# A routed feed-forward and windowed attention on one core: the experts' products in plain float32, their weights and the projection weights loaded whole, and the routing's one-hots in batches

**Profiler page.** The page is one execution under the profiler, slowest core; times in us unless marked ns, Lnnn a source line. Parts: engine busy times, 40 slices in busy tenths (PEclk is TensorE's granted clock), DMA queues, the critical chain, the costliest instruction groups (busy, mean ns, idle before and its releaser), DMA issues.

```text
span 1369.5 us, 26474 instructions
## 1 busy us (share of the span) xinstructions
PE 1316.1 (96%) x8206; PEld 1166.5 (85%) x8207; DVE 983.6 (72%) x3030; ACT 996.5 (73%) x2697; POOL 887.3 (65%) x743
## 2 busy tenths in 40 slices
PE   3889999999999999999999999999999999999997
PEld 2468899878989898989898989898989898989996
DVE  7788677566677677767776777677767776777676
ACT  4655788787777777777777777777777777777775
POOL 1468766367766766676667666766686668667763
PEclk9899999999999999999999999999999999999999
DMA  9633777821002000100010001000100010001000
GB/s 328 230 102 107 220 220 215 175 97 46 16 1 62 21 12 1 63 20 13 1 62 24 9 1 62 24 9 1 62 24 9 1 63 28 5 5 55 20 1 32
DMA packets 54574, 83.87 MB, mean 61 GB/s; under 512 B 5552, under 2 KB 40496, under 8 KB 54448
## 3 DMA queue, kind: packets, MB, share of 16 engines
q1 hardware_dynamic: 44080, 57.10, 12.9%
q0 software_dynamic: 6912, 18.88, 5.6%
q10 hardware_dynamic: 3456, 6.29, 1.4%
HBM read 55.00 MB, written 27.26 MB: 60 GB/s over the span
## 4 chain that ended last, share of the span: by engine, by line
PE 82%; DVE 8%; DMA 3%; issue 3%; POOL 2%; ACT 2%; POOLq 0%; ACTq 0%; SPq 0%; DVEq 0%
PE bank L1110 54%; PE bank L1369 6%; PE bank L1348 6%; PE bank L1295 6%; PE bank L1370 4%; PE bank L1294 4%; DMA xs<-xn_rows,slot_cur 3%; POOL xs L472 2%; DVE oht L924 1%; DVE ohp L923 1%; DVE stats L778 1%; DVE xT L840 1%; PE bank L1247 0%; DMA xg<-in_x 0%; ACT xn L579 0%
## 5 line engine op out<-in xcount | busy, mean ns | idle before, releaser
L497 POOL TENSOR_TENSOR rot<-rot,keep 128x512 f32<-128x512 f32 x256 | 332.6, 1299 | 317.5 <-ACT rot L709 317.1
L502 POOL TENSOR_TENSOR qk<-qcos,rot 128x512 f32<-128x512 f32 x256 | 328.4, 1283 | 41.1 <-DVE qcos L1008 4.7
L1110 PE MATMUL bank<-xb,wqkv_hi 128*128 128x512 f32 x1024 | 342.9, 416 | 0.0
L1025 DVE TENSOR_SCALAR p<-p,rsum 128x128 f32<-128x128 f32 (+1 forms) x512 | 276.9, 580 | 9.0
L1016 DVE CUSTOM_DVE_ANT_0 p<-bank,keep 128x128 f32<-128x128 f32 (+1 forms) x512 | 146.0, 322 | 161.5 <-PE bank L1295 161.2
L1110 PE MATMUL bank<-wo_hi,ao 128*128 128x256 f32 x1024 | 244.9, 302 | 0.9 <-DVE ao L1066 0.9
L708 ACT COPY rot<-bank 64x512 f32<-64x512 f32 x256 | 149.1, 582 | 97.6 <-PE bank L1110 96.8
L718 ACT ACTIVATE p<-p,nmax 128x128 f32<-128x128 f32 (+1 forms) x512 | 216.2, 427 | 0.7 <-DVE nmax L1016 0.4
L1110 PE MATMUL bank<-xb,wqkv_lo 128*128 128x512 f32 x512 | 201.2, 393 | 0.0
L749 ACT CAST ao<-bank 128x256 fp32r<-128x256 f32 x256 | 95.2, 372 | 126.8 <-PE bank L1370 122.3
L1008 DVE TENSOR_TENSOR qcos<-bank,keep 128x512 f32<-128x512 f32 x256 | 175.7, 686 | 4.6 <-ACT rot L709 4.2
(11 more groups left out here) (168 smaller groups left out, 2784.2 us busy)
## 6 DMA issues: line engine op xcount, KB each, us to landing
slot_rows<-yc SPq DMA_DIRECT2D x80, 128.0 KB
ffn_stage<-in_we ACTq DMA_DIRECT2D x24, 256.0 KB, 3.5
qkv_stage<-in_wqkv SPq DMA_DIRECT2D x18, 256.0 KB
xg<-in_x SPq DMA_DIRECT2D x8, 512.0 KB, 8.4
xn_rows<-xn SPq DMA_DIRECT2D x8, 512.0 KB, 5.4
xT_groups<-xT_raw SPq DMA_DIRECT2D x8, 512.0 KB, 4.1
shared_rows<-ysh SPq DMA_DIRECT2D x8, 512.0 KB, 4.2
xb_raw<-xT_groups SPq DMA_DIRECT2D x8, 512.0 KB, 5.8
```

Of the source, the lines that this page charges most:

```text
L497: nc.gpsimd.tensor_tensor(rot, rot, sin, ALU.mult).then_inc(s["d_sin"], 1)
L502: nc.gpsimd.tensor_tensor(m["qk"][head_par][par][:, :], m["qcos"][par][:, :], m["rot"][par][:, :], ALU.add).then_inc(s["d_rope"], 1)
L1025: last = ts(m["p"][par][:, cols], m["p"][par][:, cols], m["rsum"][par][:, k:k + 1], None, ALU.mult)
L1110: last = mm(dst, w[a], v[b], start=start and i == 0, stop=stop and i == 2, skip_group_check=shared_bank)
```

**Timings so far.**

- median of 3 runs: 1371.93 us (1366.72 to 1374.02)
- profiled execution: time, span: 1371.45 us, 1369.5 us
- busy: PE, PEld, DVE, ACT, POOL: 1316.1, 1166.5, 983.6, 996.5, 887.3 us
- PE busy in 0 to 60, 60 to 120, 120 to 180, 180 to 240 us: 38.1, 49.2, 56.5, 56.9 us
- first and last up product of the expert stage begin: 145.9, 268.2 us
- first gather begins: 139.3 us

**Computes.**

```python
xn = layernorm(x)                          # x [16, 256, 256] float32
q, k, v = split(xn @ w_qkv.T)              # 16 heads of 128
q, k = rope(q, k)
att = softmax(where(0 <= i - j < 64, q @ k.T * scale, -inf))
s = (att @ v) @ w_o.T
logits = xn @ router_w.T                   # 16 experts, top 2 by logits + bias
combine = softmax(logits) of the chosen two, divided by their sum
ffn = sum_e combine[:, e] * ((silu(xn @ Wu[e]) * (xn @ Wg[e])) @ Wd[e])     # 256 -> 128 -> 256
ffn = ffn + (silu(xn @ Su) * (xn @ Sg)) @ Sd                                # 256 -> 256 -> 256
out = x + s * silu(ffn)
```

**Modification.** The expert weights are loaded whole, in six transfers, into one float32 tile, and the expert stage uses plain float32 products. The split of those weights is gone. The query, key and value weights are loaded whole, in nine transfers, during the shared stage; their split stays in the expert stage. VectorE builds the one-hots in eight batches of eight (three operations each) where it had 64 pairs of operations, and ScalarE multiplies by the row number. The tile counts come after the first half of step 2 of the shared stage, where they came after step 1, and the table's parts and the x halves move too.

```diff
-            sb(low, "we_hi", [P, WE], F32R)
-            sb(low, "we_lo", [P, WE], F32R)
+            sb(low, "we", [P, WE])
+            sb(low, "qkv_raw", [P, QKV])
...
-            for i in range(2, 4):
+            for n in range(2):
+                load_we(n)
+            for i in range(2, NG):
                 load_xT(i, i % 2)
+                if i >= 4:
+                    shared_store(i - 4, LAST + i - 4 if i < 6 else i - 6, i % 2)
+                if i < 2 + WE_LOADS - 2:
+                    load_we(i)
+                else:
+                    for n in range(3):
+                        load_qkv(3 * (i - 6) + n)
...
-                weights_hi(3 * it)              # ACT; GpSimd made the low half
                 normalise_second(it + 1)
-                weights_hi(3 * it + 1)
...
+            def times_row(batch):
+                act.wait_ge(s["b_eq"], 2 * batch + 2)
+                at = batch % 4 * BATCH
+                nc.scalar.activation(m["oht"][:, at:at + BATCH, 1, :], m["oht"][:, at:at + BATCH, 1, :], ACT.Copy,
+                                     scale=m["route"][:, ROUTE["row"][0]:ROUTE["row"][1]]).then_inc(s["b_oi"], 1)
...
-                for i in range(QUARTER):
-                    ts(m["ohp"][:, at, :], iota_ps[:, 0:P], m["pos_p"][:, k, t:t + 1], None, ALU.is_equal)
-                    last = stt(m["oht"][:, at, :, :], iota_ps[:, P:P + ST].unsqueeze(1).to_broadcast([P, 2, ST]), m["pos_t"][:, k, t:t + 1],
-                               route["tok"][:, 2 * t:2 * t + 2].unsqueeze(2).to_broadcast([P, 2, ST]), ALU.is_equal, ALU.mult)
+                tt(entries(m["ohp"]), every(iota_ps[:, 0:P], P), places(m["pos_p"], P), ALU.is_equal)
+                tt(entries(m["oht"][:, :, 1, :]), every(iota_ps[:, P:P + ST], ST), places(m["pos_t"], ST), ALU.is_equal).then_inc(s["b_eq"], 1)
+                dve.wait_ge(s["b_eq"], 2 * batch + 1)
+                tt(m["oht"][:, at:at + BATCH, 0, :], m["oht"][:, at:at + BATCH, 1, :],
+                   tile_ps[:, batch * BATCH:(batch + 1) * BATCH].unsqueeze(2).to_broadcast([P, BATCH, ST]), ALU.mult).then_inc(s["b_eq"], 1)
...
                 up(i, par, 0, UP_BANKS[0], i > 0)
                 if i == 2:
+                    tile_counts()
+                    pe.wait_ge(s["a_sil"], 4)
+                if i in (5, 6):
+                    table(i - 5)
+                if not first and not last:
+                    down(i - 2, par)
+                if i == 2:
                     counts_before()
                     pe.wait_ge(s["b_sub"], 1)
-                    pe.wait_ge(s["a_sil"], 4)
-                if not first and not last:
-                    down(i - 2, par)
                 up(i, par, 1, UP_BANKS[2 if first else 1], i > 0)
...
-                if i == 1:
-                    tile_counts()
-                if 4 <= i < 6:
-                    table(i - 4)
-            for quarter in (2, 3):
-                table(quarter)
+                if i == 6:
+                    table(2)
+            table(3)
...
-                        last = mm3(bank[2 + q][:, 0:2 * F], [m["xsT"][q][:, half * DC + c, :] for half in range(2)],
-                                   [w[:, bass.ds(e[t - UG] * (DC * 2 * F) + c * 2 * F, 2 * F)] for w in (m["we_hi"], m["we_lo"])], c == 0, c == DC - 1)
+                        last = mm(bank[2 + q][:, 0:2 * F], m["xsT"][q][:, c, :],
+                                  m["we"][:, bass.ds(e[t - UG] * (DC * 2 * F) + c * 2 * F, 2 * F)], start=c == 0, stop=c == DC - 1)
...
-                    mm3(bank[6 + q][:, 0:D], [m["hcT"][q][:, half, :] for half in range(2)],
-                        [w[:, bass.ds(e[t - DN] * D + WD, D)] for w in (m["we_hi"], m["we_lo"])], True, True).then_inc(s["c_y"], 1)
+                    wait(pe, s["c_yev"], t - DN - 1)
+                    mm(bank[6 + q][:, 0:D], m["hcT"][q][:, :], m["we"][:, bass.ds(e[t - DN] * D + WD, D)], start=True, stop=True).then_inc(s["c_y"], 1)
```

More of the change, by code:

```diff
@@ L57 @@
 FW = 1024
-EW = 512
+WE_LOADS = 6
 WD = E * DC * 2 * F
@@ L64 @@
 assert QKV_PIECES == 2 * (CT - 1)
+QKV_LOADS = QKV_PIECES // 2
 V_OUT = [("wv", 0), ("wo", 0), ("wo", 1), ("wv", 1), ("wv", 2), ("wo", 2), ("wo", 3)]
@@ L71 @@
 QUARTER = 2 * NT // 4
+BT = 4
+BATCH = 2 * BT
 LAST = NG - 2
@@ L78 @@
 PAIR = 2 * GJ
-WE_FIRST = 2
 TC = NT * E // P
@@ L91 @@
 for _n, _w in (("tri", P), ("iota_p", P), ("iota_t", ST), ("tok", 2 * NT), ("rev", E), ("bias", E),
-               ("tile", TC), ("expert", 1), ("slot", 1)):
+               ("tile", TC), ("expert", 1), ("slot", 1), ("row", 1)):
     ROUTE[_n] = (at, at + _w)
@@ L180, in build @@
             sb(a, "earlier", [P, TC, NT * E], BF16)
-            m["ffn_stage"] = [sb(a, f"ffn_stage{i}", [P, EW]) for i in range(3)]
             for i in range(2):
@@ L232, in build @@
             m["xs"] = [sb(c, f"xs{i}", [P, D]) for i in range(CU)]
-            m["xsT"] = [sb(c, f"xsT{i}", [P, 2 * DC, P], F32R) for i in range(2)]
+            m["xsT"] = [sb(c, f"xsT{i}", [P, DC, P]) for i in range(2)]
             m["silc"] = [sb(c, f"silc{i}", [P, F]) for i in range(2)]
             m["hc"] = [sb(c, f"hc{i}", [P, F]) for i in range(2)]
-            m["hcT"] = [sb(c, f"hcT{i}", [P, 2, P], F32R) for i in range(2)]
-            m["qkv_stage"] = [sb(c, f"qkv_stage{i}", [P, 512]) for i in range(2)]
+            m["hcT"] = [sb(c, f"hcT{i}", [P, P]) for i in range(2)]
+            sb(c, "place_of_p", [P, 1792])
             m["yc"] = [sb(c, f"yc{i}", [P, D]) for i in range(YR)]
@@ L254, in build @@
             "pool_carrier dve_carrier sp_carrier act_carrier "
-            "keep_in route_in small_in small_hi small_lo ffn_in0 ffn_in1 ffn_in2 ffn_hi ffn_lo x_in0 x_in1 x_in2 x_in3 a_stat a_aggr a_rstd a_norm0 a_norm1 "
+            "keep_in route_in small_in small_hi small_lo we_in qkv_in x_in0 x_in1 x_in2 x_in3 a_stat a_aggr a_rstd a_norm0 a_norm1 "
             "a_xT a_raw a_rt a_rtev a_lg xn_out0 xn_out1 xn_out2 xn_out3 xT_out0 xT_out1 "
             "sx_in0 sx_in1 a_xhi a_xlo a_ug a_sil a_h a_hhi a_hlo a_y a_yev ys_out0 ys_out1 "
-            "b_const b_chain b_sub b_exp b_both b_cnt b_cntb b_cum b_eid b_row b_oh b_mm b_tab b_end "
-            "c_cur c_x0 c_x1 c_x2 c_x3 c_x4 c_x5 c_x6 c_x7 c_tx c_xhi c_xlo c_ug c_sil c_h c_ht c_hhi c_hlo c_y c_yev y_out0 y_out1 y_out2 y_out3 "
+            "b_const b_chain b_eq b_oi b_sub b_exp b_both b_cnt b_cntb b_cum b_eid b_row b_oh b_mm b_tab b_end "
+            "c_cur c_x0 c_x1 c_x2 c_x3 c_x4 c_x5 c_x6 c_x7 c_tx c_xT c_ug c_sil c_h c_ht c_hT c_y c_yev y_out0 y_out1 y_out2 y_out3 "
             "w_in0 w_in1 w_in2 w_in3 w_hi w_lo xx_in xx_hi xx_lo d_init d_proj d_qs d_cos d_sin d_rope d_v d_ve d_s d_max d_exp d_rc d_pn d_t d_te "
@@ L267, in build @@
             s[n] = ctx.enter_context(nc.semaphore(n))
-        ffn_in = [s[f"ffn_in{i}"] for i in range(3)]
         x_in = [s[f"x_in{i}"] for i in range(TURNS)]
@@ L312, in build @@
         UP_BANKS = ((4, 5), (2, 3), (6, 7))
+        ROWS_EARLY = {5: (2,), 6: (4, 5), 7: (7,)}
+        ROWS_LATE = {4: (0, 1), 5: (3,), 6: (6,)}
         @block.sync
@@ L349, in _, with load_we, load_qkv @@
                 sp.wait_ge(xT_out[par], 16 * TURNS)
-            for i in range(2, 4):
-                load_xT(i, i % 2)
[L352 to L358, removed]
+            def load_we(n):
+                cols = slice(n * WE // WE_LOADS, (n + 1) * WE // WE_LOADS)
+                sp.dma_start(m["we"][:, cols], we[:, cols]).then_inc(s["we_in"], 16)
+            def load_qkv(n):
+                cols = slice(n * FW, (n + 1) * FW)
+                sp.dma_start(m["qkv_raw"][:, cols], wqkv[:, cols]).then_inc(s["qkv_in"], 16)
+            for n in range(2):
+                load_we(n)
+            for i in range(2, NG):
+                load_xT(i, i % 2)
+                if i >= 4:
[5 more added lines that the diff above has]
+                        load_qkv(3 * (i - 6) + n)
             for i in range(NG - 4, NG):
                 shared_store(i, i - 2, i % 2)
+                if i < NG - 1:
+                    load_qkv(6 + i - NG + 4)
             sp.wait_ge(s["b_end"], 1)
@@ L365, in _ @@
                 sp.wait_ge(ys_out[par], 16 * TURNS)
-            def load_qkv(n, i):
-                sp.dma_start(m["qkv_stage"][i][:, :], wqkv[:, bass.ds(n * 512, 512)]).then_inc(w_in[i], 16)
             sp.dma_start(m["xb_raw"][0][:, :, :], xT_groups[0]).then_inc(s["xx_in"], 16)
-            for i in range(2):
-                load_qkv(i, i)
             def slot_store(t, q):
@@ L376, in slot_store, with slot_turn @@
                 sp.dma_start(slot_rows[bass.ds(t * P, P), :], m["yc"][q][:, :]).then_inc(y_out[q], 16)
-            def slot_turn(n, weights):
+            def slot_turn(n):
                 for r in range(CU):
                     slot_store(n * CU + r - DN, (r - DN) % YR)
[L381 to L384, removed]
             for t in range(CU - DN):
                 slot_store(t, t % YR)
-            with sp.Fori(1, CT - 1) as n:
```

(97 more changed lines are left out.)

11 lines of the change are left out of this document (removed).

**Effect.** The kernel now needs 0.66% less time.

| | before | changed |
|---|---|---|
| median of 9 runs | 1370.46 us | 1361.61 us (1360.61 to 1363.8) |
| ratio, 95% interval | | 0.9934 (0.9921 to 0.9946) |
| span of the profiled execution | 1369.5 us | 1359.8 us |
| shared stage's first product begins | 52.1 us | 44.6 us |
| first gather begins | 139.3 us | 121.5 us |

So 17.8 us are gained ahead of the first gather, and 8.7 of them are given back.

A forecast was written before the change was run, and what follows sets the result against it. Bounds in turn: ScalarE and VectorE in the front, mostly TensorE in the shared stage, then the expert slots, where TensorE becomes the limit. First gather -14, slots +9, transfers -2 us gave 1365 us, range 1354 to 1377.

The forecast's parts named there:

- The price: Expert slots: plain float32 products raise TensorE's work from 1.40 to about 1.64 us a slot, making it the limit, +9 us.
- The forecast 131 us of 80 slots: Expert slots: with TensorE as the limit, 80 slots take about 131 us where they took 122 us.
- The rival of 1.75 us a slot: Expert slots: plain products leave gaps among transposes and waits, 140 us, +18 against -12, 1378 us; chance of slower 0.20.
- GpSimd's rate: Expert slots: without the idle time spent waiting for TensorE, GpSimd needs about 1.32 us a slot.
- The front: Normalisation ahead of the shared stage: taking the weights' split from ScalarE and GpSimd shortens it by 6 to 7 us.
- The shared stage, the step that failed: Shared feed-forward: batched one-hots and later tile counts return 7 to 8 us of TensorE's waits for routing and x halves.
- The sum: Whole kernel: first gather 14 us sooner, slots +9 us, 2 us more gained on transfers, giving 1365 us.
- The 2 us for transfers that no longer meet the gathers: Expert stage: a further gain of 2 us because transfers no longer meet the gathers.

**Why the prediction was right, and where its account failed.**

**The main cause.** The kernel is faster because the split of the expert weights is gone. With that split put back as unused work on ScalarE and GpSimd, and its loads in 24 pieces with it, the kernel took 1381.18 us, 19.6 us more than the changed kernel's 1361.61, and 10.5 us more than the kernel before in the same series, about what the plain products cost. So without the removal of the split the rest of the change gains next to nothing. The traces show four ways in which the split costs time: its pieces stood in ScalarE's sequence; where it was put back, one of its loads stood in the chain of waits for 6.2 us; GpSimd's subtractions held back VectorE's short operations (1.1 to 1.25 us in place of 0.16); and the waits that followed put TensorE to its lower clock (3.59 us in place of 1.89 for four router products). How the 19.6 us divide among the four was not measured. They are also not quite what the split cost in the kernel before: the parts, -19.6 for the split, +9.4 for the plain products and -1.2 for one-hots and order, come to -11.4 us, and -8.9 were measured. In the run with the split put back, GpSimd's subtractions fell on more of VectorE's short operations than they had in the kernel before.

**The price.** The forecast said that plain float32 products make TensorE the limit of the slots at about 1.64 us each, +9 us. It was 1.63 us a slot, and the stretch of the up products grew by 6.7 us (122.3 to 129.0). A kernel with three float32r products in the slots, which leaves out the split of the weights and so does not compute the reference's result, took 1352.17 us, 9.4 us less. That is the price of the plain products in this kernel. The forecast 131 us of 80 slots was set against a distance of 122 us that holds 79; this made the term 2 us too large. The rival of 1.75 us a slot did not come about: the plain products leave no gaps.

**GpSimd's rate.** The forecast put GpSimd at about 1.32 us a slot without its waits for TensorE. That sum added only the gathers and the idle time before them, 104.5 us of a window of 110, and took off all that was booked as waiting for TensorE. With three float32r products, where the chain of waits ran through GpSimd, eight gathers took 11.8 us, 1.48 us each. This did not touch the forecast time, as 1.63 lies above both. It fits that three products came to 1.505 us a slot and not to TensorE's own 1.40, so that only about half of what the plain products add to TensorE (0.23 us a slot, 18 us in all) is lost.

**The front.** 6 to 7 us were forecast, 7.5 came (the shared stage's first product moved from 52.1 to 44.6 us), and with the split put back it began 8.8 us later again, at 53.4.

**The shared stage, the step that failed.** The prediction wrote that "batched one-hots (44 us of VectorE before, about 25 after) and the later tile counts should return 7 to 8 us". The stage got 10.3 us shorter, but these two did not do it. With the one-hots in single pairs and the whole old order of tile counts and table parts the stage took 80.1 us, 3.2 more than in the changed kernel (76.9) and 7.1 less than before (87.2); the kernel took 1362.79 us, 1.2 more. With single pairs alone it took 1363.39 us, with the old tile counts alone 1363.65: about 2 us each, no more than the runs' own spread. The batches did cut VectorE's work on the one-hots from 45.5 us to 9.7 + 6.5 + 6.6 = 22.8, and in the kernel before that work did stand in the chain of waits, 30% of it from 40 to 139 us. But TensorE was close behind: with the batches VectorE waited 9.0 us for TensorE, with single pairs 1.9. The step left out that next limit. That the sum came near was luck in this term: another 7.1 us came in its place. They came with the split gone and with VectorE's work on the x halves (the low parts of the shared stage's input) in earlier places among the one-hots. Both matter: with the split put back and everything else new the stage took 87.5 us, as long as before; and the last x half, for which 48 products of TensorE wait, stands six pairs of one-hots earlier, an estimated 3.3 us at the 0.55 us that the traces show from pair to pair. The x halves were not put back alone, so how the 7.1 us divide stays open.

**The batches and the order hang together.** With the batches kept and TensorE's old order of tile counts and table parts put back the kernel took 1369.92 us, as slow as before. The batches move the multiplication by the row number to ScalarE, and the old order asks for the table's first part before ScalarE gets there: TensorE waits 3.6 us, then needs 2.23 us for products that take 1.28. So the new order repairs what the batches would break; together they are worth 1.2 us between medians, which noise covers.

**The sum.** Forecast -14 + 9 - 2 from 1371.93 gave 1365 us; measured 1361.61. The gain ahead of the first gather was 17.8 us, not 14. The 2 us for transfers that no longer meet the gathers were not shown: the kernel with three float32r products passes a slot in 1.505 us where the kernel before took 1.548, which allows up to 3.4 us, but the staging of the query, key and value weights was not put back alone, so that stays open.

**What to carry to other kernels.**

A conversion that runs on idle engines is not free where GpSimd and VectorE work in one stretch, and a wait of TensorE has a second price in its clock: look for short VectorE operations that last as long as a GpSimd instruction, and for granted clocks below 1.00 behind waits. When a product of three float32r passes is replaced by a plain one, price both sides in the stage where each is paid: here 9.4 us in the slots against 19.6 us of splitting and its loads elsewhere. Shortening the engine that stands in the chain buys only the distance to the next one: 22.7 us less work of VectorE bought 3.2 us of the stage. And a step moved to a third engine can make an order of work bad that was good.

**What the runs showed of the hardware that was not expected.**

A VectorE operation on 8 elements took 1.25 us beside a GpSimd subtraction and 0.16 us without it. A wait of TensorE of 5.42 us in the kernel before was followed by a granted clock of 0.52 in the window 70 to 72 us, and with single one-hots and the old order a wait of 3.3 us was followed by 0.50 in 60 to 65 us. Such a stretch need not cost much in the end: that last kernel had it, and was 1.2 us slower than one without. GpSimd passed its gathers at 1.48 us each where it set the pace, though one took 0.95 us.
